# Ten edge tiles in the last group, x group 90 moved to 86, and x loads issued from ScalarE's queue

## The edit

The last group now holds ten tiles, the last 1,280 edges, of which 1,088 are its own; there are 782 pairs in place of 784. The steps of the pipeline still run to `NG * PAIRS + 2`, since the node tiles sit in them. ScalarE writes the last group's row of local indices in its new order (`last_row`) in quad 9, and it is stored apart. The last x group is group 86 and not 90, and the loops around it move. The loads of x chunks 4 to 11 and of the last part quad are issued by ScalarE after it has kept a quad's transpose, no longer by SyncE between the stores of P. Behind the store of window 110 the last window is loaded first and the two sums of the end tiles after it.

```diff
@@ -54,7 +54,10 @@
     OVER = NG * GE - E
     WIN = L
     PAIRS = TG // 2
-    NU = NG * PAIRS
+    REAL = E - (NG - 1) * GE
+    TL = 2 * (-(-REAL // (2 * L)))
+    GL = TL * L
+    NU = (NG - 1) * PAIRS + TL // 2
     AW = HID + 2
     DUMMY = NPAD
     NE = -(-E // L)
@@ -64,7 +67,7 @@
     UNROLL = 2 * PAIRS
 
     LAG = 15
-    X_GROUPS = (0, 18, 42, 66, 90)
+    X_GROUPS = (0, 18, 42, 66, 86)
     NX = len(X_GROUPS)
     AHEAD = 2
     NZ = max(NT + 1, NG + 4)
...
@@ -353,7 +357,7 @@
             return (a, a + max(0, b - a) // unroll * unroll)
 
 
-        GROUP_LOOPS = [(4, 16), (20, 40), (44, 64), (68, 88), (92, 108)]
+        GROUP_LOOPS = [(4, 16), (20, 40), (44, 64), (68, 84), (88, 108)]
         EDGE_LOOPS = [(a * PAIRS, b * PAIRS) for a, b in GROUP_LOOPS]
 
         def from_x(g):
@@ -387,8 +391,6 @@
             @block.sync
             def _(sp):
                 def load_x(c):
-                    if c >= 4:
-                        sp.wait_ge(s.h_ok, 2 * (c - 3))
                     sp.dma_start(x_quads[:, 2 * c % RING:2 * c % RING + 2, :], x_rows[:, 2 * c:2 * c + 2, :]).then_inc(x_sem[c % 4], 16)
 
                 for c in range(2):
@@ -402,11 +404,6 @@
                     sp.dma_start(begins[:, 0:NG - 1], dst[0:(NG - 1) * GE].rearrange("(o g e) -> o g e", o=1, e=GE)[:, :, 0]).then_inc(s.begins_in, 16)
                     sp.dma_start(begins[:, NG - 1:NG], dst[TAIL0:TAIL0 + 1].rearrange("(o n) -> o n", o=1)).then_inc(s.begins_in, 16)
 
-                def load_x_rest():
-                    sp.wait_ge(s.x_pad, 1)
-                    sp.dma_start(x_quads[0:ROWS, LASTQ % RING, :],
-                                 x[LASTQ * QUAD * L:N, :].rearrange("(p t) d -> p (t d)", t=QUAD)).then_inc(s.x_rest_in, 16)
-
                 for tile, source in ((w1b[:, :], re_w1[D:2 * D, :]), (w1c[:, :], re_w1[2 * D:3 * D, :]),
                                      (w2[:, :, :], re_w2.rearrange("(k p) n -> p k n", p=L)),
                                      (b2_all[:, :], re_b2.partition_broadcast(L)),
@@ -425,30 +422,30 @@
                 def store_locals():
                     sp.wait_ge(s.tail_masked, 1)
                     sp.dma_start(local_dram, local[0:NG, :]).then_inc(s.local_st, 16)
-                    sp.wait_ge(s.row_ok, 2)
-                    sp.dma_start(local_row_dram, local_row[0:NG, :]).then_inc(s.local_st, 16)
-
-                def edge_slice(g, size):
+                    sp.wait_ge(s.row_ok, 3)
+                    sp.dma_start(local_row_dram[0:NG - 1, :], local_row[0:NG - 1, :]).then_inc(s.local_st, 16)
+                    sp.dma_start(local_row_dram[NG - 1:NG, 0:GL], last_row[NG - 1:NG, :]).then_inc(s.local_st, 16)
+
+                def tiles_of(g):
+
+                    return TL if g.turn is None and g.k == NG - 1 else TG
+
+                def edge_slice(g):
 
                     if g.turn is None:
-                        e0 = TAIL0 if g.k == NG - 1 else g.k * GE
-                        return slice(e0, e0 + size)
+                        return slice(E - GL, E) if g.k == NG - 1 else slice(g.k * GE, (g.k + 1) * GE)
                     assert g.last < NG - 1
-                    return bass.ds(g.i * GE, size)
+                    return bass.ds(g.i * GE, GE)
 
                 def load_idx(g):
                     if g.least(4):
                         sp.wait_ge(s.pre_ok, PAIRS * (g.i - 3))
                         apart(sp)
-                    sp.dma_start(idx[:, g.k % 4, :], src[edge_slice(g, GE)].rearrange("(p t) -> p t", t=TG)).then_inc(idx_sem[g.k % 4], 16)
+                    sp.dma_start(idx[:, g.k % 4, 0:tiles_of(g)], src[edge_slice(g)].rearrange("(p t) -> p t", t=tiles_of(g))).then_inc(idx_sem[g.k % 4], 16)
 
                 load_idx(Step(0))
                 load_idx(Step(1))
                 for q in range(NQ):
-                    if q % 2 == 0 and 4 + q // 2 < NXC:
-                        load_x(4 + q // 2)
-                    if q == 2 * (NXC - 4):
-                        load_x_rest()
                     if q == 11:
                         store_locals()
                     store_P(Step(q))
@@ -476,15 +473,15 @@
                     if g.least(2):
                         sp.wait_ge(s.dist_ok, PAIRS * (g.i - 1))
                         apart(sp)
-                    sp.dma_start(row[:, b, :], local_row_dram[bass.ds(g.i, 1), :].rearrange("o e -> (o e)").partition_broadcast(L)).then_inc(row_sem[b], 16)
+                    sp.dma_start(row[:, b, 0:tiles_of(g) * L], local_row_dram[bass.ds(g.i, 1), 0:tiles_of(g) * L].rearrange("o e -> (o e)").partition_broadcast(L)).then_inc(row_sem[b], 16)
                     if g.least(2):
                         sp.wait_ge(s.eT_ps, PAIRS * (g.i - 1))
                         apart(sp)
-                    sp.dma_start(e_in[:, b, :, :], edge_attr[edge_slice(g, GE), :].rearrange("(p t) d -> p t d", t=TG)).then_inc(e_sem[b], 16)
+                    sp.dma_start(e_in[:, b, 0:tiles_of(g), :], edge_attr[edge_slice(g), :].rearrange("(p t) d -> p t d", t=tiles_of(g))).then_inc(e_sem[b], 16)
                     if g.least(2):
                         sp.wait_ge(s.oh_ok, PAIRS * (g.i - 1))
                         apart(sp)
-                    sp.dma_start(col[:, b, :], local_dram[bass.ds(g.i, 1), :].rearrange("o (p t) -> (o p) t", t=TG)).then_inc(col_sem[b], 16)
+                    sp.dma_start(col[:, b, 0:tiles_of(g)], local_dram[bass.ds(g.i, 1), GE - tiles_of(g) * L:GE].rearrange("o (p t) -> (o p) t", t=tiles_of(g))).then_inc(col_sem[b], 16)
 
                 def zero_tile(t):
                     sp.dma_start(sums_dram[t.span(L), :], zeros[:, :]).then_inc(zero_sem[t.k % 4], 16)
@@ -544,10 +541,11 @@
                         apart(sp)
                         sp.dma_start(sums_dram[bass.ds(node, WIN), :], win_out[:, stored.k % 2, :]).then_inc(s.win_st, 16)
                         if stored.turn is None and stored.k == NG - 2:
-                            sp.wait_ge(s.win_st, 16 * (NG - 1))
+                            load_window(g.back(1), node_after, [g.back(-1)])
                             for i in range(2):
                                 sp.dma_start(end_S[:, i, :], sums_dram[end_node[i]:end_node[i] + L, :]).then_inc(s.end_S_in, 16)
-                        load_window(g.back(1), node_after, [g.back(-1)])
+                        else:
+                            load_window(g.back(1), node_after, [g.back(-1)])
                     if stored.turn is None and stored.k == NG - 4:
                         load_end()
                     t = g.back(LAG + 2)
...
@@ -664,7 +662,7 @@
                         apart(pool)
                         if from_x(g):
                             return
-                        for u in range(PAIRS):
+                        for u in range(TL // 2 if g.turn is None and g.k == NG - 1 else PAIRS):
                             if g.least(2):
                                 pool.wait_ge(s.pre_ok, PAIRS * (g.i - 2) + u + 1)
                                 apart(pool)
@@ -728,6 +726,16 @@
                     act.wait_ge(s.hT_ps, q + 1)
                     nc.scalar.activation(hT_all[:, q * QUAD * L:(q + 1) * QUAD * L], hT_bank[q % 2][:, :], ACT.Relu).then_inc(s.hT_ok, 1)
 
+                def load_x(c):
+
+                    act.wait_ge(s.h_ok, 2 * (c - 3))
+                    act.dma_start(x_quads[:, 2 * c % RING:2 * c % RING + 2, :], x_rows[:, 2 * c:2 * c + 2, :]).then_inc(x_sem[c % 4], 16)
+
+                def load_x_rest():
+                    act.wait_ge(s.x_pad, 1)
+                    act.dma_start(x_quads[0:ROWS, LASTQ % RING, :],
+                                 x[LASTQ * QUAD * L:N, :].rearrange("(p t) d -> p (t d)", t=QUAD)).then_inc(s.x_rest_in, 16)
+
                 def take_P(q):
                     for half in range(2):
                         act.wait_ge(s.P_ps, 2 * q + half + 1)
@@ -740,6 +748,10 @@
                     take_std(q)
                 for q in range(NQ):
                     keep_hT(q)
+                    if q % 2 == 1 and 4 <= (q + 7) // 2 < NXC:
+                        load_x((q + 7) // 2)
+                    if q == LASTQ - RING + 1:
+                        load_x_rest()
                     if q >= 1:
                         take_P(q - 1)
                     if q + 3 < NQ:
@@ -752,6 +764,10 @@
                         q0 = (NG - 1) // 32 * 32
                         nc.scalar.activation(local[q0:NG, 0:OVER], local[q0:NG, 0:OVER], ACT.Identity, bias=fill_col[q0:NG, 0:1],
                                              scale=keep_col[q0:NG, 0:1]).then_inc(s.tail_masked, 1)
+                    if q == 9:
+                        act.wait_ge(s.tail_masked, 1)
+                        nc.scalar.copy(last_row[q0:NG, :].rearrange("g (t p) -> g t p", p=L),
+                                       local[q0:NG, GE - GL:GE].rearrange("g (p t) -> g t p", t=TL)).then_inc(s.row_ok, 1)
                     if q == 8:
```

(18 more changed lines are left out.)

## What the kernel has to compute

```python
h = jnp.maximum(_layernorm(x, axis=-1), 0.0)
rel_inputs = jnp.concatenate([h[src], h[dst], edge_attr_128], axis=-1)
rel_effects = relu(rel_inputs @ re_w1 + re_b1) @ re_w2 + re_b2
agg_effects = jax.ops.segment_sum(rel_effects, dst, num_segments=12500)
effect_inputs = jnp.concatenate([h, agg_effects], axis=-1)
out = x + relu(effect_inputs @ ea_w1 + ea_b1) @ ea_w2 + ea_b2
```

## Baseline

| | before |
|---|---|
| median of three executions | 1992.39 us |
| profiled execution: its time, and its span | 1992.89 us, 1991.1 us |
| TensorE matmul busy | 1915.3 us (96%), 15,358 instructions |
| VectorE busy | 1755.4 us (88%) |
| ScalarE busy | 1519.5 us (76%) |
| GpSimd busy | 1490.3 us (75%) |
| L672, gathers of P rows | x1498, mean 946 ns; idle before them 457.9 us, 407.9 us of it issue |
| L1060, VectorE adds gathered rows | x749, mean 692 ns; 19.3 us idle for the gathers |
| L749, ScalarE's pass over 1,792 columns of the local indices | 1.69 us |
| granted clock, mean of the execution | 0.992 |

### Profiler output for the unedited kernel

How to read it: one execution, slowest core, us unless ns; L and a number is a source line. 1 busy time by engine, 2 the same in 40 slices (tenths; PEclk the granted TensorE clock), 3 DMA queues, 4 the chain that set the end, 5 groups by cost and what they waited for, 6 DMA issues and landing times.

```text
span 1991.1 us, 58479 instructions
## 1 busy us (share of the span) xinstructions
PE 1915.3 (96%) x15358; PEld 1864.3 (94%) x15358; DVE 1755.4 (88%) x4096; ACT 1519.5 (76%) x3781; POOL 1490.3 (75%) x1588
## 2 busy tenths in 40 slices
PE   6799998899999999999999999999999999999999
PEld 5689987799999999999999999999999999999998
DVE  8679988879999999789899997999999979989997
ACT  5568867678887887778788877888888768777886
POOL 7777777777777777777777777777777777777774
PEclk9899999999999999999999999999999999999999
DMA  8877776777777777777777777777787877777774
GB/s 280 301 225 223 239 222 194 215 206 233 240 238 236 235 239 221 213 230 235 231 234 233 236 231 223 234 233 233 234 235 235 234 208 235 240 230 234 237 237 139
DMA packets 255679, 458.38 MB, mean 230 GB/s; under 512 B 74712, under 2 KB 171185, under 8 KB 255574
## 3 DMA queue, kind: packets, MB, share of 16 engines
q1 hardware_dynamic: 180558, 255.95, 40.9%
q0 software_dynamic: 74144, 201.03, 35.1%
q10 hardware_dynamic: 872, 0.17, 0.1%
HBM read 398.94 MB, written 50.70 MB: 226 GB/s over the span
## 4 chain that ended last, share of the span: by engine, by line
PE 73%; DVE 7%; DMA 7%; issue 5%; POOL 4%; SPq 1%; ACT 1%; DVEq 0%; ACTq 0%; POOLq 0%
PE bank L1303 8%; PE bank L1336 7%; PE bank L1306 7%; PE bank L1304 7%; PE bank L1307 7%; PE bank L1305 7%; PE bank L1337 7%; PE bank L1280 7%; POOL area L672 4%; DMA e_in<-in_edge_attr 3%; PE bank L1235 2%; PE bank L1251 2%; PE bank L1268 2%; PE bank L1264 2%; PE bank L1263 2%
## 5 line engine op out<-in xcount | busy, mean ns | idle before, releaser
L672 POOL DMA_INDIRECT area<-P_dram,idx x1498 | 1417.3, 946 | 457.9 <-issue 407.9
L825 ACT ACTIVATE hhi<-bank 128x512 fp32r<-128x512 f32 x784 | 473.0, 603 | 297.4 <-DVE bank L1060 185.5
L1060 DVE TENSOR_TENSOR bank<-bank,area 128x512 f32<-128x512 f32 x749 | 518.6, 692 | 39.4 <-DMA area<-P_dram,idx 19.3
L1091 DVE SCALAR_TENSOR_TENSOR hlo<-bank,hhi 128x512 fp32r<-128x512 f32 x784 | 537.2, 685 | 11.3 <-ACT hhi L825 2.7
L1303 PE MATMUL bank<-whi,ehi 128*128 128x256 f32 x1568 | 512.2, 327 | 9.7 <-DVE hlo L1091 9.5
L1071 DVE TENSOR_TENSOR elo<-bank,ehi 128x256 fp32r<-128x256 f32 x784 | 328.5, 419 | 146.6 <-ACT ehi L819 131.1
L1336 PE MATMUL bank<-hhi,oh 128*128 128x258 f32 x1568 | 450.4, 309 | 0.3 <-DVE hlo L1091 0.3
L1306 PE MATMUL bank<-Qhi,ohT 128*128 128x256 f32 x1568 | 443.2, 283 | 0.0
L1307 PE MATMUL bank<-Qlo,ohT 128*128 128x256 f32 x1568 | 442.8, 282 | 0.0
L1304 PE MATMUL bank<-wlo,ehi 128*128 128x256 f32 x1568 | 442.6, 282 | 0.0
L1305 PE MATMUL bank<-whi,elo 128*128 128x256 f32 x1568 | 442.4, 282 | 0.0
(11 more groups left out here) (127 smaller groups left out, 2446.5 us busy)
## 6 DMA issues: line engine op xcount, KB each, us to landing
e_in<-in_edge_attr SPq DMA_DIRECT2D x112, 896.0 KB
row<-local_row_dram SPq DMA_DIRECT2D x112, 448.0 KB, 5.0
area<-P_dram,idx POOLq DMA_INDIRECT x1498
sums_dram<-zeros SPq DMA_DIRECT2D x116, 129.0 KB
win<-sums_dram SPq DMA_DIRECT2D x112, 129.0 KB
sums_dram<-win_out SPq DMA_DIRECT2D x111, 129.0 KB
P_dram<-area SPq DMA_DIRECT2D x25, 512.0 KB, 4.7
S_in<-sums_dram SPq DMA_DIRECT2D x95, 129.0 KB
```

The lines of the kernel that those rows point to most:

```text
L672: nc.gpsimd.indirect_dma_start(out=P_in[:, b, t, :], out_offset=None, in_=P_dram[:, :], in_offset=bass.IndirectOffsetOnAxis(ap=idx[:, g.k ...
L825: nc.scalar.activation(hhi[:, v.k % 2, :, 0:HID], pre[v.k % 2], ACT.Relu).then_inc(s.hi_ok, 1)
L1060: nc.vector.tensor_tensor(pre[b], pre[b], P_in[:, g.k % 2, 2 * at:2 * at + 2, :], ALU.add).then_inc(s.pre_ok, 1)
L1091: nc.vector.scalar_tensor_tensor(hlo[:, b, :, 0:HID], pre[b], 0.0, hhi[:, b, :, 0:HID].bitcast(f32), ALU.max, ALU.subtract).then_inc(s.lo_ ...
```

## Timing with the edit

Change in run time: +0.5%.

The changed kernel takes 2002.09 us (median of five executions, 2000.94 to 2003.83), against 1992.39 us (1990.29 to 1992.91): a ratio of 1.005 with a 95% interval of 1.0039 to 1.006. It is slower by half a per cent. The profiled execution took 2002.42 us with a span of 2000.3 us; the span before was 1991.1 us.

What follows compares the result with a forecast made beforehand. From group 1 on TensorE was taken to set the pace, with GpSimd's gathers close behind. Gains of 2.2 us (tail), 1.5 us (x loads' queue) and 0.5 us (x group) sum to 4.2 us, giving 1988.2 us, range 1984.5 to 1991.5.

Steps and rivals of the forecast that it cites:

- A queue of their own should halve VectorE's wait for x; a net gain of 1.5 us.: Stage one: x loads on a queue apart from the P stores halve VectorE's 3.5 us wait; net gain 1.5 us.
- one more copy: Stage one: ScalarE's added copy, estimated at 1.3 us, with most of ScalarE's added work hidden in waits for TensorE.
- The way to the other side: Stage one: ScalarE's nine issues and copy, 5.4 us, fall on the chain; 1995.6 us; slower by over 0.2% at 0.07.
- The tail, 2.2 of 4.5 us.: Last group: two fewer pairs take 4.5 us from TensorE, but the transfer chain leaves a gain of about 2.2 us.
- The x group, 0.5 us at most, since GpSimd was never blocked.: Last x group moved from 90 to 86: gathers and loops unchanged, GpSimd never blocked near it, gain at most 0.5 us.

## Looking back

### Why the prediction was wrong

The forecast was 1988.2 us, 4.2 us less; it came to 2002.09 us, 9.7 us more.

**The main cause.** Two transfers of stage one whose number of rows does not divide by 16 held up the stage by 14.4 us: the last copy of P began at 100.4 us instead of 86.0. The first is new: to give the last group its own row of local indices, the change stores 111 rows in one transfer where there were 112. Those 111 packets took 11 us with at most four in flight, against 3 to 4 us for the 112. The store of P issued 2.1 us behind took 16.5 us to land, where 8.6 us is the longest that the trace of the kernel before shows, and ScalarE stood 9.2 us for its buffer. The second is old: the last 53 rows of x. From SyncE's queue they had gone in 5.1 us; from ScalarE's queue they took 9.8 us, and ScalarE, held by the stall, issued them at 72.9 us, where SyncE had issued them at 64.4 us, so VectorE waited 6.4 us. The whole change with the 111 rows sent as 96 and 15 and the 53 as 48 and 5 has its last copy of P at 86.1 us and a ratio of 1.0002 (0.9990 to 1.0015) where the change had 1.005.

The delay of the stage shows only in part in the time. With the queue's move alone the last copy came 8.0 us later and the ratio says 3.6 us (1.4 to 5.8); in the changed kernel with the queue back where it was, 9.7 us more in the stage less 2.2 us in the tail stand against 4.2 us (2.2 to 6.2). The copies are read from one execution of each kernel, and what takes up the difference is not shown.

**"A queue of their own should halve VectorE's wait for x; a net gain of 1.5 us."** This step failed. The wait grew from 3.5 to 12.4 us. With the queue's move alone in the kernel before, the ratio is 1.0018 (1.0007 to 1.0029) and the wait 10.5 us; with the 53 rows sent in two parts as well it is 4.4 us and the ratio 1.0001. Even in the whole change with both transfers in two the wait is 3.5 us, as it was, and the stage is no shorter: a queue of their own gave the loads nothing. In the three kernels that load the 53 rows whole from ScalarE's queue they took 9.8 to 10.9 us beside the stores of P, and 5.0 or 5.1 us in the four that load them whole from SyncE's queue. A likely reason is that the two queues share the DMA engine that carries these rows; the trace does not name the engine. The Trainium skill says in "DMA: Bandwidth & Descriptors", section "Issuing engines are not separate DMA queues", that transfers of all issuing engines interleave on the same 16 DMA engines; the halved pace agrees with it.

**The store of the local indices was not costed at all.** The prediction saw "one more copy" on ScalarE and priced it at 1.3 us; it took 2.53 us:

```profile
45.18 2.53 ACT L769 CAST row<-area 16x1280 bf16<-16x1280 f32 x1
```

It did not read that the store beside it lost a row. With the queue back where it was, but 111 rows in one store, the ratio is 1.0021 (1.0011 to 1.0031) and the last copy of P at 95.7 us; in two stores 1.0003 and 88.0 us. So the copy of the last row and the third store, which are still in it, are not the main cause.

**The way to the other side** was given as ScalarE's own time, 5.4 us on the chain. The direction was right and the mechanism not: ScalarE lost its time in a wait for a store of P, and in the whole change with both transfers in two, with all nine issues and the copy in place, nothing of it is left on the stage (86.1 against 86.0 us).

**The tail, 2.2 of 4.5 us.** This held. From the start of VectorE's addition to window 110 to the end it took 18.6 us before and 16.5 us after. The five other kernels with ten tiles have 16.3 to 17.0 us, the two with fourteen 18.6 us. The path held too: the first end product began 6.4 us behind the issue of the store of window 110, where 6.6 us were forecast and it had been 8.8 us.

**The x group, 0.5 us at most, since GpSimd was never blocked.** It is blocked now. Group 86 comes four groups earlier. From 1550 to 1600 us, where it falls, GpSimd was busy for 34.26 us, and no other stretch of 50 us between 150 and 1950 us had under 37.7 us. It waited there up to 1.3 us at a time for VectorE to free its buffers:

```profile
1550.00:1600.00 50.00, 49.23 (x393) 47.92 (x393) 39.31 (x94) 36.21 (x93) 34.26 (x37) 1.00 0.69 195
```

(The columns are busy time and instructions of TensorE, its weight loads, VectorE, ScalarE and GpSimd, then granted clock, DMA share and GB/s.) That is about 3.5 us of GpSimd. The five other kernels with group 86 have 34.5 to 35.5 us in the same stretch, and the three with group 90 nowhere less than 37.2 us. The move was never made by itself. What it does to the time is not settled: from the last copy of P to window 110 the traces have 1886.5 us (before), 1885.2 and 1880.7 us (fourteen tiles, group 90) and 1882.2 to 1889.3 us (ten tiles, group 86), so this stretch varies by more than any effect of the change. The 3.1 us that the changed kernel gained there lie within that. For the same reason the gain of the tail, 0.11% of the time, is not seen in any ratio. In the whole change with both transfers in two, a stage as long as before and a tail 2.2 us shorter would make 0.9989, just outside the interval of the measured 1.0002 (0.9990 to 1.0015): so either that is chance, or some 2 us are lost between the two, to the move of the group or to something else. No run here tells these apart.

### What to carry to other kernels

Look at the number of rows of every transfer that a change touches, not only at its bytes: going from 112 to 111 rows took a store from under 4 to 11 us, and the four stores of P behind it took 14.3 to 16.5 us to land. Splitting an uneven transfer into a part of a multiple of 16 rows and a small rest helped both times: one more issue brought the end of the stage 6.3 and 7.7 us forward. And before loads move to the queue of an engine that works, ask which waits stand ahead of the issue in that engine's order, and what the loads will then share the DMA engines with.

### What was not expected of the hardware

- A store of 111 rows of 3,584 B kept at most four packets in flight over 11 us; 112 rows of the same size went in 3 to 4 us with 16 or 17 in flight, and 96 and 15 rows in 3.5 us (5.7 us in the whole change with both transfers in two).
- A load of 53 rows of 2,048 B, with at most two packets in flight, started 15 to 21 packets in 2 us behind the stores of P in one queue, mostly eight beside them in another, and all 53 in 2.5 us when sent as 48 and 5. From issue to landing it took 9.71 us in the first case and 14.91 us in the second; in the third VectorE did not wait for it.
- ScalarE's copy of 16 rows of 1,280 strided elements took 2.53 us, more than its pass over 112 rows of 1,792 with 1.78 us (1.69 us on the chain).
- The stalls took clock as well. In the changed kernel TensorE was busy for 5.39 us of the 10 from 63 to 73 us, and the granted clock from 50 to 100 us is 0.84, where it was 0.89 before; eight of its stage-one products took 3.48 us on the chain at 90.22 us, at 1.2 GHz, and 1.97 us at 2.4 GHz. At this place it is 1.5 of the 14.4 us. In the whole change with both transfers in two, as in the kernel before, the granted clock from 50 to 86 us is 1.00.
